# Reordered first loads, batch 0's modulation spread by TensorE, and new instruction orders in an adaLN block with routed experts

**Profile.** The page is one execution under the profiler, slowest core; times in us unless marked ns, Lnnn a source line. Parts: engine busy times, 40 slices in busy tenths (PEclk is TensorE's granted clock), DMA queues, the critical chain, the costliest instruction groups (busy, mean ns, idle before and its releaser), DMA issues.

```text
span 191.3 us, 3428 instructions
## 1 busy us (share of the span) xinstructions
PE 154.1 (81%) x819; PEld 127.3 (67%) x820; DVE 118.5 (62%) x399; ACT 68.2 (36%) x153; POOL 82.1 (43%) x99
## 2 busy tenths in 40 slices
PE   7699999969569719800499998999899889994992
PEld 5254788858448618600399977998799778783781
DVE  6224689698999694960116746676567766711695
ACT  3314345453423400400254533454444577701110
POOL 7000000002778777774004747667676764740000
PEclk9999999999975966995569999999999999999699
DMA  5999499999972323222736899999999994218982
GB/s 172 386 384 424 149 273 422 424 409 338 363 276 95 112 89 113 89 109 85 234 91 181 256 339 271 368 330 291 296 312 339 313 340 148 84 63 309 410 297 86
DMA packets 31400, 48.15 MB, mean 252 GB/s; under 512 B 3935, under 2 KB 26245, under 8 KB 30352
## 3 DMA queue, kind: packets, MB, share of 16 engines
q1 hardware_dynamic: 27032, 37.74, 58.5%
q0 software_dynamic: 3792, 8.53, 12.1%
q10 hardware_dynamic: 552, 1.58, 2.1%
HBM read 29.59 MB, written 20.20 MB: 260 GB/s over the span
## 4 chain that ended last, share of the span: by engine, by line
PE 41%; DVE 21%; DMA 12%; issue 11%; POOL 8%; ACT 4%; POOLq 1%; DVEq 0%; SPq 0%; ACTq 0%
PE bank L597 15%; PE bank L608 8%; POOL slots L1137 7%; DMA contrib<-sb_eo,sb_back_i 6%; PE bank L583 5%; PE bank L471 3%; DMA sb_contrib<-contrib 3%; PE bank L370 2%; DVE sb_bn L664 2%; PE bank L655 2%; DVE sb_res L962 2%; DVE sb_contrib L952 1%; DMA sb_xin<-slots 1%; DVE sb_gated L697 1%; DVE sb_res L704 1%
## 5 line engine op out<-in xcount | busy, mean ns | idle before, releaser
L1215 POOL DMA_INDIRECT contrib<-sb_eo,sb_back_i x47 | 46.0, 979 | 35.6 <-DVE sb_back_i L908 18.7
L1137 POOL DMA_INDIRECT slots<-sb_rows,sb_slot_i x32 | 32.7, 1023 | 51.4 <-DVE sb_slot_i L787 41.9
L597 PE MATMUL bank<-sb_xT,sb_w_sb 128*128 128x128 f32 (+3 forms) x256 | 40.5, 303 | 3.1 <-issue 1.1
L597 PEld LDWEIGHTS bank<-sb_xT,sb_w_sb 128*128 128x128 f32 x256 | 35.7, 199 | 5.1 <-issue 4.7
L1065 ACT ACTIVATE sb_xT<-bank 128x512 f32<-128x512 f32 x32 | 19.1, 597 | 30.7 <-PE bank L583 30.5
L608 PE MATMUL bank<-sb_w_sb,sb_act 128*128 128x256 f32 x94 | 26.1, 386 | 0.8 <-DVE sb_act L913 0.7
L583 PE MATMUL bank<-sb_ident,sb_xin 128*128 128x128 f32 x94 | 16.5, 289 | 12.4 <-DMA sb_xin<-slots 12.4
L583 PEld LDWEIGHTS bank<-sb_ident,sb_xin 128*128 128x128 f32 x94 | 12.8, 150 | 15.9 <-issue 13.3
L913 DVE TENSOR_TENSOR sb_act<-sb_g_act,bank 128x256 f32<-128x256 f32 x32 | 13.5, 421 | 14.9 <-ACT sb_g_act L1070 12.8
L918 DVE COPY sb_eo<-bank 128x512 f32<-128x512 f32 x32 | 21.8, 680 | 0.0
L1070 ACT ACTIVATE sb_g_act<-bank 128x256 f32<-128x256 f32 x32 | 12.2, 381 | 16.8 <-PE bank L597 16.5
(11 more groups left out here) (145 smaller groups left out, 233.2 us busy)
## 6 DMA issues: line engine op xcount, KB each, us to landing
slots<-sb_contrib SPq DMA_DIRECT2D x8, 1056.0 KB, 11.8
sb_w_sb<-in_L_ffn_w_dram SPq DMA_DIRECT2D x32, 256.0 KB
sb_xin<-slots SPq DMA_DIRECT2D x16, 264.0 KB
sb_w_sb<-in_L_ffn_w_dram SPq DMA_DIRECT2D x32, 128.0 KB
sb_contrib<-contrib SPq DMA_DIRECT2D x8, 512.0 KB, 7.4
sb_xin<-slots SPq DMA_DIRECT2D x16, 132.0 KB
sb_modB<-mod_rows SPq DMA_DIRECT2D x4, 512.0 KB, 11.4
sb_res<-in_L_attn_x_dram SPq DMA_DIRECT2D x4, 256.0 KB, 9.4
```

The lines of the kernel that those rows point to most:

```text
L597: mm = pe.matmul(two((b_q, b_k)[u % 2])[:, i, 0:width], w13_sb[:, u, k, i * I:(i + 1) * I], xT[:, u % 2, k, 0:width], start=(k == 0), stop ...
L1137: pool.indirect_dma_start(slots_dram, bass.IndirectOffsetOnAxis(ap=slot_i[:, j, k:k + 1], axis=0), rows[:, j, :], None, bounds_check=E * C ...
L1215: pool.indirect_dma_start(contrib_dram, bass.IndirectOffsetOnAxis(ap=back_i[:, r, h:h + 1], axis=0), eo[:, r, h, :], None, bounds_check=la ...
```

**Starting point.**

- measured, median of 3: 193.2 us (192.83 to 193.54)
- profiled execution: 192.98 us, span 191.3 us
- PE / PEld busy: 154.1 us (81%) / 127.3 us (67%)
- DVE / ACT / POOL busy: 118.5 / 68.2 / 82.1 us
- chain that ended last: PE 41%, DVE 21%, DMA 12%, issue 11%, POOL 8%

**Reference program.**

```python
x = L0_attn_x                                        # 4 batches x 256 tokens x 256, f32
mod = (_silu(L0_c) @ L0_wmod).reshape(4, 6, 1, -1)   # c: 4 x 256, wmod: 256 x 1536
sa, ca, ga, sb, cb, gb = (mod[:, i] for i in range(6))
ga = (2 * (ga >= 0) - 1) * jnp.maximum(jnp.abs(ga), 0.25)     # gb likewise
h = _layernorm(x) * (1 + ca) + sa
x = x + ga * attention(h)     # windowed, relu(sim)**2, then w_o
h = _layernorm(x) * (1 + cb) + sb
x = x + gb * ffn(h)           # rmsnorm, gate, top 4 of 32 experts with 256 slots each,
return x                      # silu(g) * u, down; a shared expert; plus the residual
```

**Patch.** The later two thirds of `wmod` move from ScalarE's queue to SyncE's, behind `w_o`, and `w_attn` is loaded in two pieces, the part for q and k first. TensorE runs four more idle products before the first modulation product, which now stands ahead of batch 0's transposes; the transposes of its result follow at once. Batch 0's `modB` comes from two products with a one-row selector (`batch_row`) and two copies on ScalarE, not from HBM. Five fills instead of three are issued ahead of the modulation's store. The orders of TensorE and ScalarE for batches 0 and 1 change, and ScalarE loads the square root's table early.

```diff
             load_x(0)
-            sp.dma_start(wa[:, :, :], ...).then_inc(wa_loaded, 16)
+            sp.dma_start(wa[:, 0:2 * KB, :], wa_blocks[:, 0:2 * KB, :]).then_inc(wa_loaded, 16)
+            sp.dma_start(wa[:, 2 * KB:, :], wa_blocks[:, 2 * KB:, :]).then_inc(wv_loaded, 16)
             sp.dma_start(wo[:, :, :], ...).then_inc(wo_loaded, 16)
+            sp.dma_start(wm[:, :, 2 * D:], ...).then_inc(wm2_loaded, 16)
             load_x(1)
...
-            fill(0, 3)
+            fill(0, 5)
             sp.wait_ge(mod_step, 5)
             sp.dma_start(mod_dram, mod[:, 2:6, :]).then_inc(mod_stored, 16)
+            fill(5, 1)
             sp.wait_ge(mod_stored, 16)
-            for b in range(B):
+            for b in range(1, B):
                 sp.dma_start(modB[:, b, :, :], mod_dram[b:b + 1].to_broadcast([P, 4, D])).then_inc(modB_loaded[b], 16)
-                if b == 1:
-                    fill(3, FILLS - 3)
+            fill(6, FILLS - 6)
...
             mm.then_inc(cT_mm, 1)
-            tp_x(0)
+            for i in range(WARM_AGAIN):
+                pe.matmul(b_v[:, 0:T], xnT[:, 0, 0, 0:P], xnT[:, 0, 0, :], start=True, stop=True)
             pe.wait_ge(cT_ready, 1)
             mod_of(0, b_q)
+            tp_x(0)
+            pe.wait_ge(mod_copied, 1)
+            for j in range(2 * KB):
+                mm = pe.transpose(b_rt[:, 64 + j * B:64 + (j + 1) * B],
+                                  mod[:, j // KB, (j % KB) * P:(j % KB + 1) * P], ident[0:B, 0:B])
+            mm.then_inc(modT_mm, 1)
...
+            def spread_mod(i):
+                if i:
+                    pe.wait_ge(modB_ready, i)
+                else:
+                    pe.wait_ge(mod_step, 5)
+                    pe.wait_ge(consts, 6)
+                pe.matmul(b_k[:, :], batch_row[:, :], mod[:, 2 + 2 * i:4 + 2 * i, :].rearrange("b a d -> b (a d)"),
+                          start=True, stop=True).then_inc(modB_mm, 1)
...
             transpose_w(b_o, ...)
-            pe.wait_ge(mod_copied, 1)
-            for j in range(2 * KB):
-                mm = pe.transpose(...)
-            mm.then_inc(modT_mm, 1)
             mod_of(1, b_k)
             mod_of(2, b_xn)
...
             sim(0)
+            spread_mod(0)
             v_of(0)
+            o_of(0)
+            spread_mod(1)
             g_of(1)
-            for b in range(B):
+            tp_x(2)
+            sim(1)
+            v_of(1)
+            g_of(2)
+            pe.wait_ge(wT_ready, 4)
+            for b in range(1, B):
                 o_of(b)
...
             def gate_attention(b):
                 dve.wait_ge(o_mm, b + 1)
-                dve.wait_ge(modB_loaded[b], 16)
+                wait_mod(b, 1)
...
             act_e.activation(c_act[:, :], c_sb[:, :], ACT.Silu).then_inc(c_silu, 1)
+            act_e.wait_ge(eps_ready, 2)
+            act_e.activation(wsum[:, 0:2], eps[:, :], ACT.Sqrt)
...
+            def modB_evac(i):
+                copy(modB[:, 0, 2 * i:2 * i + 2, :].rearrange("p a d -> p (a d)"), b_k[:, :], modB_mm, i + 1, modB_ready)
...
             hT_of(1)
-            v_evac(0)
-            for b in range(B):
+            modB_evac(0)
...
+            attn_of(0)
+            v_evac(0)
+            ln1_root(2)
+            ln1_root(3)
+            modB_evac(1)
+            g_evac(1)
+            ln2_root(0)
+            hT_of(2)
+            squares_of(0)
+            rms_root(0)
+            for b in range(1, B):
+                attn_of(b)
+                if b == 1:
+                    v_evac(1)
...
```

More of the change, by code:

```diff
@@ L48 @@
 LAG = 1 + AHEAD
-WARM = 4
+WARM, WARM_AGAIN = 4, 4
 SCALED = (0, 3, 6)
@@ L62, in adaln_block @@
     slots_dram = nc.dram_tensor("slots", [E * CAP, ROW], F32, kind="Internal").ap()
+    mod_dram = nc.dram_tensor("mod_rows", [B, 4, D], F32, kind="Internal").ap()
     contrib_dram = nc.dram_tensor("contrib", [B * T * TOPK, D], F32, kind="Internal").ap()
-    mod_dram = nc.dram_tensor("mod_rows", [B, 4, D], F32, kind="Internal").ap()
     with ExitStack() as ctx:
@@ L157, in adaln_block @@
         eo = sb("eo", [P, XRING, NH, D])
+        batch_row = eo[0:B, 0, 0, 0:P]
         match = sb("match", [P, 2, NH, TOPK])
@@ L180, in two @@
             return b[:, :].rearrange("p (k n) -> p k n", k=2)
-        c_loaded, wm_loaded, wm2_loaded, wa_loaded = sem("c_loaded"), sem("wm_loaded"), sem("wm2_loaded"), sem("wa_loaded")
+        c_loaded, wm_loaded, wm2_loaded, wa_loaded, wv_loaded = [sem(s) for s in (
+            "c_loaded", "wm_loaded", "wm2_loaded", "wa_loaded", "wv_loaded")]
         x_loaded = [sem(f"x_loaded{b}") for b in range(B)]
@@ L193, in adaln_block @@
             "c_silu", "cT_mm", "cT_ready", "mod_mm", "mod_copied", "mod_step")]
-        modT_mm, modT_ready, mod_stored = sem("modT_mm"), sem("modT_ready"), sem("mod_stored")
+        modT_mm, modT_ready = sem("modT_mm"), sem("modT_ready")
+        modB_mm, modB_ready, mod_stored = sem("modB_mm"), sem("modB_ready"), sem("mod_stored")
         modB_loaded = [sem(f"modB_loaded{b}") for b in range(B)]
@@ L256, in _ @@
             load_x(0)
-            sp.dma_start(wa[:, :, :], w_attn.rearrange("(o p) d -> p o d", p=P)).then_inc(wa_loaded, 16)
+            wa_blocks = w_attn.rearrange("(o p) d -> p o d", p=P)
+            sp.dma_start(wa[:, 0:2 * KB, :], wa_blocks[:, 0:2 * KB, :]).then_inc(wa_loaded, 16)
+            sp.dma_start(wa[:, 2 * KB:, :], wa_blocks[:, 2 * KB:, :]).then_inc(wv_loaded, 16)
             sp.dma_start(wo[:, :, :], w_o.rearrange("(k p) d -> p k d", p=P)).then_inc(wo_loaded, 16)
+            sp.dma_start(wm[:, :, 2 * D:], wmod.rearrange("(k p) n -> p k n", p=P)[:, :, 2 * D:]).then_inc(wm2_loaded, 16)
             load_x(1)
@@ L499, in _ @@
             transpose_w(b_o, lambda i: wo[:, i % KB, (i // KB) * P:(i // KB + 1) * P], 2 * KB, P)
-            pe.wait_ge(mod_copied, 1)
-            for j in range(2 * KB):
-                mm = pe.transpose(b_rt[:, 64 + j * B:64 + (j + 1) * B],
-                                  mod[:, j // KB, (j % KB) * P:(j % KB + 1) * P], ident[0:B, 0:B])
-            mm.then_inc(modT_mm, 1)
             mod_of(1, b_k)
@@ L509, in _ @@
             pe.wait_ge(wT_ready, 2)
+            pe.wait_ge(wv_loaded, 16)
             fold(b_sim, lambda f: wa[:, 2 * KB + f, :], lambda f: woT[:, f, :])
@@ L518, in _ @@
             sim(0)
+            spread_mod(0)
             v_of(0)
+            o_of(0)
+            spread_mod(1)
             g_of(1)
-            for b in range(B):
+            tp_x(2)
[4 more added lines that the diff above has]
+            for b in range(1, B):
                 o_of(b)
-                if b >= 1:
-                    tp_xn(b - 1)
+                tp_xn(b - 1)
                 if b + 1 < B:
                     v_of(b + 1)
[L527 to L530, removed]
+                logits_of(b - 1)
                 if b + 2 < B:
@@ L537, in _ @@
                     shared_up(0)
-                if b >= 1:
-                    prefix(b - 1)
+                prefix(b - 1)
                 if b + 2 < B:
@@ L690, in relu, with wait_mod @@
                                          op0=ALU.max, op1=ALU.mult).then_inc(relu_done, 1)
+            def wait_mod(b, n):
+                if b:
+                    dve.wait_ge(modB_loaded[b], 16)
+                else:
+                    dve.wait_ge(modB_ready, n)
             def gate_attention(b):
                 dve.wait_ge(o_mm, b + 1)
-                dve.wait_ge(modB_loaded[b], 16)
+                wait_mod(b, 1)
                 if b:
@@ L708, in add_residual @@
                     dve.wait_ge(h2_ready, NT * b)
+                wait_mod(b, 2)
                 for n in range(NT):
@@ L739, in route @@
                 if b == 0:
-                    dve.wait_ge(consts, 7)
+                    dve.wait_ge(consts, 8)
                 dve.tensor_copy(logits[:, :, :].rearrange("p n e -> p (n e)"), b_rt[:, 0:NT * E]).then_inc(logits_copied, 1)
@@ L819, in _ @@
             ln1_apply(0)
-            dve.wait_ge(wT_mm, 1)
-            dve.tensor_copy(wqk[:, :, :], two(b_sim)).then_inc(wT_ready, 1)
             dve.wait_ge(modT_mm, 1)
@@ L826, in _ @@
                                   b_rt[:, 64 + i * KB * B:64 + (i + 1) * KB * B], plus, None, ALU.add).then_inc(modT_ready, 1)
+            dve.wait_ge(wT_mm, 1)
+            dve.tensor_copy(wqk[:, :, :], two(b_sim)).then_inc(wT_ready, 1)
             dve.wait_ge(wT_mm, 2)
@@ L968, in _ @@
             act_e.dma_start(wm[:, :, 0:2 * D], wmod.rearrange("(k p) n -> p k n", p=P)[:, :, 0:2 * D]).then_inc(wm_loaded, 16)
-            act_e.dma_start(wm[:, :, 2 * D:], wmod.rearrange("(k p) n -> p k n", p=P)[:, :, 2 * D:]).then_inc(wm2_loaded, 16)
             act_e.wait_ge(c_loaded, 16)
             act_e.activation(c_act[:, :], c_sb[:, :], ACT.Silu).then_inc(c_silu, 1)
+            act_e.wait_ge(eps_ready, 2)
+            act_e.activation(wsum[:, 0:2], eps[:, :], ACT.Sqrt)
             def copy(dst, src, ready, n, done):
```

(17 more changed lines are left out.)

**Predicted.** TensorE's instruction order, and behind it GpSimd, was taken to bound the first two batches' set-up. Terms -1.5 + 0.9 + 0.6 - 0.3 gave -0.3 us, stated as -0.4 us: 192.8 us, range 191.6 to 194.0.

**After the run.** Slower: a run takes 1.5% more time than it did.

The kernel after takes 195.73 us (median of 4 runs, 193.61 to 197.05), the kernel before beside it 193.01 us (190.57 to 193.54). The ratio is 1.0153, 95% interval 1.0083 to 1.0222: 1.5% slower. The forecast was 192.8 us, range 191.6 to 194.0. The profiled execution took 195.95 us, 2.97 us over that of the kernel before.

A forecast was written before the change was run, and what follows sets the result against it.

The forecast's parts named there:

- The path: From TensorE's order through batch 1's gating and VectorE to GpSimd's 32 stores: the end moves by what the first store moves.
- the price of the spreads: On TensorE before batch 1's attention product: two spreads of 512 columns cost 0.44 us each, 0.9 us.
- the head start: At TensorE's start: the second modulation products, at 13.96 us, start about 1.5 us earlier (1.0 to 1.9).
- The waits: On TensorE: batch 0's attention product waits about 0.6 us for its values' copy; about 0.3 us of another wait goes.
- the wait that was to go: On TensorE, ahead of the third batch's product: a wait of about 0.3 us goes away.
- The way to the other side: Mod rows behind five fills come after 36 us, batch 1's gating waits, stores slip some 1.5 us: 194.7 us; slower 0.16.
- the spread removes no wait: At batch 0's gating, 28.61 us: no idle time before it, VectorE being busy with later batches' input, so no gain.

**Why the prediction was wrong.**

**The main cause.** The change is slower because it puts two more products on TensorE, the spreads that lay batch 0's modulation rows over the partitions, and two waits for copies, just where TensorE's order bounds the kernel: from batch 0's first score product to batch 1's attention product 12.10 us became 15.40 us. With batch 0's modulation read back from HBM again and the new orders kept, this stretch was 12.90 us; with the spreads kept and the orders of the kernel before, 14.16 us; with both put back 12.19 us, and the time was that of the kernel before (ratio 1.0021, 0.9966 to 1.0076). So the spreads are the larger part, 2.0 us (14.16 - 12.19) in the old order and 2.5 us (15.40 - 12.90) in the new one; the order is 0.7 us without them and 1.2 us with them.

**The path was right.** The prediction said that TensorE's order sets batch 1's gating (VectorE's product of the attention's result with the modulation), that VectorE then works nearly without a gap to the slot numbers, and that GpSimd's 32 stores carry any shift to the end. The first store moved by 2.81 us, the last by 2.97, the profiled execution by 2.97. That the last two are equal is in part luck: from the last store's start to the end the span has 102.8 us in one trace and 105.4 us in another. The ratios to the kernel before bear the path out better. They are 1.0021 with both put back, 1.0145 with the spreads in the old orders, 1.0153 and 1.0114 as changed, and 1.0237 with each spread issued twice, which of 193 us is +0.4, +2.8, +3.0 and +2.2, and +4.6 us. The first store, counted from the first modulation product, moved by -0.2, +1.7, +2.9 (both times) and +4.6 us.

**The step that failed: the price of the spreads.** They were put at 0.44 us each, 0.9 us in all. That was read from a row of the chain that showed eight instructions in 3.54 us; but a float32 product appears there as two instructions, so the eight are four products of 512 columns, 0.88 us each. The trace has each spread as two instructions and 1.05 us, 2.1 us in all. A second product right behind the first cost 0.86 us, so about 0.2 us of the 1.05 go with the change from another kind of product. The Trainium skill, FP8 and Floating Point Precision, section TensorE Precision Notes, says that true FP32 takes four passes through the array; from that 4 x 512 columns at 2.4 GHz are 0.85 us, an estimate, and the 0.86 us agree.

**A second term missed: the head start.** The second modulation products were to start 1.5 us earlier; in the kernel after they started 0.42 us earlier in the chain (13.54 against 13.96 us). The first modulation product was shorter, 1.82 us against 2.88, as said. But it hardly started earlier (8.29 against 8.38 us), because the four idle products ahead of it, 2.87 us, ran until 8.29 us. And some 0.7 us of the 1.06 us that it gained went behind it: the transposes of its result, which now follow at once, started 0.67 us after its end, when ScalarE's copy of it, 0.59 us, was done; batch 0's own transposes, 0.66 us, ran meanwhile. In the kernel before these stood ahead of it in the chain:

```profile
7.26 1.12 PE bank L359 x4
```

In two other executions the idle products took 1.99 us, and then the second modulation products started at 12.51 and 12.52 us, 1.45 us earlier: the 1.5 us is what the best executions give, not the profiled one.

**The waits were nearly right.** The attention product's wait for the copy of its values was put at 0.6 us and took 0.78; the wait that was to go, 0.3 us, had been 0.27. Not foreseen were 0.25 us for the copy of batch 1's score operand and some 0.44 us in small pieces behind the spreads and the waits. The sum in measured terms: -0.41 + 2.10 + 0.78 + 0.25 - 0.27 + 0.44 - 0.08 = 2.81 us, where the prediction had -0.3; the -0.08 is the way from the attention product to the first store, 11.99 us against 12.07. Of the 3.1 us between them the spreads' price is 1.2 and the head start 1.1.

**The way to the other side that was named did not happen.** It was that five fills ahead of the modulation's store make batch 1's gating wait for its rows. That gating waited 2.81 us, for TensorE; the transfers of the later batches' rows were issued from 26.33 us on and landed at most 8.2 us after their issue, by some 35 us, and the gating began at 38.72 us. With the five fills kept and the orders undone its wait was the 0.88 us of the kernel before, for TensorE again.

That the spread removes no wait held: batch 0's gating had no idle time before it in the kernel before. The change took work off the transfers, for which no engine waited there, and put it on the engine that had no slack.

**What to carry to other kernels.**

Before moving a broadcast from a transfer to TensorE, ask which engine's order bounds the stretch: here nothing waited for the transfer, and each product cost its whole 1.05 us. Count products, not rows: divide a group's time by the number of products in the code, since a float32 product shows as two instructions. An order that puts a product right behind the one that makes its operand lays the copy between them bare (0.78 us here); the old order had another batch's product there.

**What the runs showed of the hardware.**

The same four idle float32 products of 256 columns took 1.99 us (twice), 2.25, 2.87, 2.88 and 2.94 us in six executions with the same instructions ahead of them on TensorE, and what follows started up to 1.04 us earlier or later (7.18 to 8.22 us). The granted clock is 1.00 in all these rows, and also in the kernel before, where an instruction of 512 columns took 0.72 us between 8 and 11 us and 0.44 us from 14 us on; so the difference shows in the durations and not in the granted clock of the rows. The Trainium skill, TensorE: Matmul & The Clock Gate, section What's actually happening, says that the number of slow products at the start varies from run to run; the traces agree, with 1.99 to 2.94 us for the same products.
